# Second pair's token mix placed ahead of the first taps, more tap copies on ScalarE, values by transposes, and a new order of the last norms

## Chip, cores and metric

The kernel runs on one core of a Trainium2 chip. The metric is device time in microseconds (us), the median of several executions. TensorE (PE) multiplies matrices, VectorE (DVE) and ScalarE (ACT) work element by element, GpSimd (POOL) does a few side products, and the SyncE queue (SP) issues the DMAs. Lines such as L924 are lines of the kernel before.

## What is computed

The input x is 32 images of 32 channels by 16 times by 25 joints, so 400 tokens of 32 channels for each image. The reference does three things in a row:

```python
# 1. graph convolution and temporal branches
x = concat(x[:, :h], x[:, h:] @ A_flat); x = concat(x[:, :h] @ A_intra, x[:, h:] @ A_inter)
y = relu(bn(Wgc @ (x + x @ An)))                     # h = 16 channels, An from A_learned
b1, b2 = bn(tconv(relu(bn(Wb @ y)), 5 taps, dilation 1 or 2))
b3, b4 = bn(maxpool3(relu(bn(Wb3 @ y)))), bn(Wb4 @ y)
t = relu(concat(b1, b2, b3, b4) + res)               # tokens
# 2. attention over the 400 tokens of an image, on ln(t)
Q, K, V = rotated, entangled and plain projections
t = t + softmax(exp(-(q2 + k2 - 2 * Q @ K.T))) @ V
# 3. recurrent part on ln(t)
Wx = batchnorm(ln(t) @ W.T);  y_t = sigmoid(Wx_t + y_(t-1) @ V.T), 400 steps;  t = t + y
```

## The kernel before

All 128 partitions hold four images of 32 channels, a *group*. There are G = 8 groups, worked in PAIRS = 4 pairs; `par` is the member of a pair, 0 or 1. Each engine has its own program written out by hand, in the order in which it runs, and they meet at semaphores. A stage that stands later in one engine's text cannot run earlier on it, whatever is ready.

The first stage of a pair i goes through these steps. `mix_v(i)` on TensorE (L900) mixes joints, 16 small products for each group, from the token layout `xk` into a PSUM bank; it needs the tokens that SP loads (`load_tokens(i + 1)` is issued as soon as `mix_v(i)` has ended). VectorE copies the bank (`y_copy`, L630), TensorE mixes channels (`mix_c`, L910), ScalarE applies the ReLU (L379), TensorE makes the four branches (`branches`, L915), and ScalarE writes them to `zp` (L383, 96 partitions with ReLU, then 32 partitions plain, which gives `plain_ready`). The temporal taps need shifted copies of `zp`: eight copies of 32 partitions by 400 for each group, four for branch 1 and four for branch 2. VectorE makes six (L643, in `tap_inputs`, beside the two maxima of the pool, L638 and L647), ScalarE makes the two of `ACT_TAPS` (L393). `taps` on TensorE adds two products on them (L924) and one on `zp` itself (L928). VectorE adds x (`add_x`, L653) and ScalarE ends with a ReLU into `t0` (L401, `t0_ready`).

The second stage of pair i is the first norm and the projections: `center` (L938), square (L407), `variance` (L946), inverse root (L412, L416), `norm` (L661), `project_kq` (L951, L952), `value_products` (L957 and L960) and `entropies` (L973). `value_products` turns the normed tokens of a group, `xl`, so that tokens lie on partitions: three products of 128 by 128 with the identity as moving operand, and four small ones for the last 16 tokens (columns of 32, one for each image). ScalarE copies the result to `vst`. In the loop over pairs TensorE runs the second stage of pair i and the first stage of pair i + 1 interleaved, in the order `mix_v(i+1)`, `center(i)`, `mix_c(i+1)`, `variance(i)`, `branches(i+1)`, `project_kq(i)`, then for each member `value_products` and `taps(i+1)`, then `entropies(i)`. Ahead of the loop stand three products of constants (L993, L994, L995), `branches(0)` and `taps(0)`. The last pair's second stage (with L986 for the entropies) lies among the first scores.

An fp32 product shows as two passes in the trace, so L924 x4 is two products.

Then comes the attention, one group after another, with exponentials on ScalarE (inner, L475 and L481, and outer, L488 and L494) and scores and value products on TensorE. Each group ends with a second norm: `center2` (L1082), square, `variance2` (L1088), log and exponential of `norm2` (L510, L513), `project2` (L1097 on TensorE, L738 on VectorE) and `stats` (L744). For the last three groups, G - 3 to G - 1 (5, 6 and 7), ScalarE takes the squares too (L503). After L744 of group 7 follow the sums of the batch norm (L773, L775), small products (L1161, L1162), bank primings and fills, and the recurrence (L1169 with the sigmoids of L569), then the output.

## Time and profile before

| | us |
|---|---|
| median of 3 executions | 210.53 (210.19 to 210.53) |
| the profiled execution | 211.11 |
| its span on the core | 209.3 |
| TensorE busy in the span | 187.4 |
| ScalarE busy | 162.2 |
| VectorE busy | 112.3 |

The profiled execution is 1.8 us longer than its span, and 0.6 us longer than the median. Busy shares are means over stages. The chain of waits follows the work that ended last back in time and says which engine the end waited for at each moment. All times below count from the start of the span.

### The profile page before, as it was taken

The page shows a single profiled execution, that of the slowest core. Times are in us where ns is not written, and L with a number is a line of the kernel's source. Part 1 is how long each engine was busy: PE and PEld are TensorE (multiplying, and loading weights), DVE is VectorE, ACT ScalarE, POOL GpSimd, SP SyncE. Part 2 cuts the span into 40 slices and gives each one's busy share as a digit, 9 for nine tenths or more (in the row PEclk, how much of TensorE's full clock was granted, in tenths as well). Part 3 has the DMA queues.
Part 4 walks back from the last instruction along what each step waited for, and adds up shares of the span by engine and source line. Part 5 has one row for each costly group of instructions (what it writes and reads, how often), then busy time and mean ns, then how long its engine had stood idle before and what let it go on. Part 6 is the DMA issues. An engine that isn't in the chain of part 4 may idle for free.

```text
span 209.3 us, 3337 instructions
## 1 busy us (share of the span) xinstructions
PE 187.4 (90%) x1244; PEld 94.6 (45%) x1244; DVE 112.3 (54%) x212; ACT 162.2 (77%) x266; POOL 21.9 (10%) x35
## 2 busy tenths in 40 slices
PE   6795999999999998997989989999999999299950
PEld 6772555564654643442233323332333345178840
DVE  0437819725932942510155486657655733876990
ACT  3129279969969989999999989999999956287740
POOL 7000000160043016062000000000000000000000
PEclk9998899999999999999999999999999999969995
DMA  6960020020000000000121111111111000000026
GB/s 170 355 203 23 3 80 0 2 81 27 1 0 24 6 0 20 10 0 0 42 59 55 30 50 32 42 39 44 39 39 41 5 0 0 0 0 0 3 74 244
DMA packets 6137, 9.65 MB, mean 46 GB/s; under 512 B 776, under 2 KB 5064, under 8 KB 5992
## 3 DMA queue, kind: packets, MB, share of 16 engines
q1 hardware_dynamic: 6120, 9.42, 14.4%
q8 instruction: 11, 0.18, 0.3%
q14 instruction: 6, 0.05, 0.1%
HBM read 6.14 MB, written 3.28 MB: 45 GB/s over the span
## 4 chain that ended last, share of the span: by engine, by line
PE 68%; DVE 12%; ACT 7%; DMA 7%; issue 3%; SPq 1%; DVEq 0%
PE ps L1021 6%; PE ps L924 6%; PE ps L1048 6%; PE ps L1169 4%; PE ps L900 3%; PE ps L951 3%; PE ps L938 3%; PE ps L928 3%; PE ps L957 3%; PE ps L910 3%; PE ps L1082 3%; PE ps L952 3%; DVE arena L711 3%; DMA scaled<-us 3%; PE ps L1055 2%
## 5 line engine op out<-in xcount | busy, mean ns | idle before, releaser
L475 ACT ACTIVATE arena<-ps 128x1600 f32<-128x1600 f32 x24 | 36.0, 1500 | 3.2 <-PE ps L1025 3.2
L488 ACT ACTIVATE arena<-arena 128x1600 f32<-128x1600 f32 x24 | 36.8, 1534 | 0.0
L711 DVE RECIPROCAL arena<-sums 128x400 f32<-128x400 f32 x6 | 15.9, 2653 | 19.7 <-DMA sums<-scaled 19.7
L1021 PE MATMUL ps<-qf,kf 32*128 32x400 f32 x192 | 22.9, 546 | 2.2 <-ACT arena L475 1.9
L1048 PE MATMUL ps<-arena,vst 128*32 128x400 f32 x192 | 20.7, 510 | 0.0
L643 DVE COPY arena<-arena 32x400 f32<-32x400 f32 x48 | 17.2, 358 | 0.9
L1169 PE MATMUL ps<-yb,cst 128*128 128x120 f32 (+1 forms) x102 | 15.8, 293 | 0.3 <-DVE yb L800 0.2
L924 PE MATMUL ps<-arena,cst 128*128 128x400 f32 x32 | 13.8, 559 | 2.3 <-DVE arena L643 2.3
L1021 PEld LDWEIGHTS ps<-qf,kf 32*128 32x128 f32 x192 | 7.6, 182 | 16.9 <-issue 12.3
L1169 PEld LDWEIGHTS ps<-yb,cst 128*128 128x128 f32 x102 | 13.9, 195 | 2.4 <-issue 0.6
L661 DVE TENSOR_TENSOR arena<-ps,arena 128x400 f32<-128x400 f32 x8 | 4.2, 570 | 19.8 <-ACT arena L416 19.8
L569 ACT ACTIVATE yb<-ps 128x120 f32<-128x120 f32 (+1 forms) x51 | 11.7, 259 | 4.1 <-PE ps L1169 2.3
L379 ACT ACTIVATE arena<-ps,small 128x400 f32<-128x400 f32 x8 | 5.4, 684 | 8.4 <-PE ps L910 8.4
L383 ACT ACTIVATE arena<-ps,small 96x400 f32<-96x400 f32 (+1 forms) x16 | 10.5, 675 | 0.9 <-PE ps L915 0.7
L704 DVE COPY us<-ps 128x400 f32<-128x400 f32 x8 | 4.6, 572 | 12.1 <-PE ps L1055 12.1
L350 POOL TENSOR_TENSOR vt<-vst,cst 128x128 f32<-128x128 f32 x8 | 3.5, 452 | 64.4 <-ACT vst L429 56.4
L401 ACT ACTIVATE t<-arena,small 128x400 f32<-128x400 f32 x8 | 5.0, 628 | 6.1 <-DVE arena L653 6.0
L1048 PEld LDWEIGHTS ps<-arena,vst 128*32 128x32 f32 x192 | 4.0, 108 | 12.6 <-issue 9.2
L792 DVE TENSOR_SCALAR ps<-ul,small 128x480 f32<-128x480 f32 (+4 forms) x15 | 8.8, 656 | 1.5 <-ACT yb L569 1.5
L951 PE MATMUL ps<-arena,prep 128*128 128x400 f32 x16 | 7.1, 525 | 2.0 <-DVE arena L661 2.0
L924 PEld LDWEIGHTS ps<-arena,cst 128*128 128x128 f32 x32 | 5.8, 200 | 6.5 <-issue 3.3
L393 ACT COPY arena<-arena 32x400 f32<-32x400 f32 x16 | 8.4, 522 | 0.3
(172 smaller groups left out, 343.7 us busy)
## 6 DMA issues: line engine op xcount, KB each, us to landing
arena<-x_tok SPq DMA_DIRECT2D x4, 400.0 KB
t<-x SPq DMA_DIRECT2D x1, 1600.0 KB, 11.8
scaled<-us SPq DMA_DIRECT2D x6, 200.0 KB, 1.9
sums<-scaled SPq DMA_DIRECT2D x24, 50.0 KB, 2.0
out<-kf SPq DMA_DIRECT2D x2, 600.0 KB, 3.7
cst<-consts SPq DMA_DIRECT2D x1, 1104.0 KB, 8.1
de<-arena SPq DMA_DIRECT2D x4, 100.0 KB, 1.7
out<-kf SPq DMA_DIRECT2D x1, 400.0 KB, 5.1
```

The source lines that it names most:

```text
L383: return nc.scalar.activation(zp[par][lo:hi, PAD:PAD + N], ps[lo:hi, 2 * par, 0:N], f, bias=bn_h2[lo:hi, S_Z:S_Z + 1], scale=bn_s2[lo:hi, ...
L475: nc.scalar.activation(prob[g % 2][:, NB * q:NB * q + NB, :], ps[:, 0:NB, 0:N], ACT.Exp, scale=2.0).then_inc(e1_done, 1)
L488: nc.scalar.activation(p, p, ACT.Exp).then_inc(p_ready, 1)
L569: nc.scalar.activation(y_part(h, s + 1), step_slot(h, place(sweep, s)), ACT.Sigmoid).then_inc(y_ok[h], 1)
L643: last = nc.vector.tensor_copy(*tap_input(par, j, k))
L711: nc.vector.reciprocal(rden, sums[:, :]).then_inc(rden_ready, 1)
L792: nc.vector.tensor_scalar(step_slot(h, place(sweep, lo), hi - lo).rearrange("p (s n) -> p s n", s=hi - lo), ul[:, lo:hi, CHAINS[h][0]:CHAI ...
L924: mm_(ps[:, 2 * par + 1, 0:N], cst[:, o + P * j:o + P * j + P], tap_in[par][j], start=(j == 0), stop=False)
L951: mm_(ps[:, 4 + 2 * par, 0:N], aq[:, 1, :], xl[par], start=True, stop=True)
L1021: mm_(ps[:, b, 0:N], kf[C * b:C * b + C, g, P * q:P * q + P], qf[C * b:C * b + C, g, :], start=True, stop=False)
L1048: mm_(ps[C * b:C * b + C, PV_BANK, 0:N], vst[:, g, NB * k + b, :], prob[g % 2][:, NB * k + b, :], start=(k == 0), stop=False, skip_group_c ...
L1169: mm_(step_slot(h, place(sweep, s)), c_("vT"), y_part(h, s), start=False, stop=True, skip_group_check=True).then_inc(pre[h], 1)
```

## The change

Four things change. First, `mix_v(1)` is issued right after `branches(0)`, ahead of `taps(0)`. Its results go to banks 5 and 7 (`mixed_bank`), because banks 0 and 2 still hold the branches of pair 0. To free banks 5 to 7, the three products of constants all go to bank 4, and VectorE copies all three ahead of the first tap copies; `y_copy(1)` moves to just behind `add_x(0)`. Three waits come with it on TensorE (`wc_ready` ahead of the first centering, `y0_ready` ahead of the first variance, `plain_ready` ahead of the second pair's branches, where before the second token mix had it). Second, for pair 0 ScalarE makes three tap copies of branch 2 for group 0 and four for group 1, and VectorE five and four in all. Third, the three large products of `value_products` are issued by `nc.tensor.transpose` with the same operands; the four small ones stay products. Fourth, ScalarE's log and exponential for group 5 come ahead of the square of group 7.

```diff
+        FIRST_ACT_TAPS = ((1, 2, 3), (0, 1, 2, 3))
+        def act_taps(i, par):
+            return FIRST_ACT_TAPS[par] if i == 0 else ACT_TAPS
+        def mixed_bank(i, par):
+            return 5 + 2 * par if i == 1 else 2 * par
...
-                    for k in ACT_TAPS:
+                    for k in act_taps(i, par):
                         last = nc.scalar.copy(*tap_input(par, 1, k))
...
-            for g in range(G - 3, G):
-                norm2(g, 0)
-            for g in range(G - 3, G):
+            norm2(G - 3, 0)
+            norm2(G - 2, 0)
+            for step in range(1, 3):
+                norm2(G - 3, step)
+            norm2(G - 1, 0)
+            for g in range(G - 2, G):
                 for step in range(1, 3):
                     norm2(g, step)
...
+                    mine = [[tap_input(par, j, k) for k in range(len(OUTER)) if j == 0 or k not in act_taps(i, par)]
+                            for j in range(2)]
+                    for stack in mine:
+                        for dst, src in stack:
+                            last = nc.vector.tensor_copy(dst, src)
+                        if stack:
+                            last.then_inc(u_ready, 1 if mine[1] else 2)
...
-            nc.vector.tensor_copy(aq[:, 0, :], ps[:, 6, 0:P])
-            nc.vector.tensor_copy(aq[:, 1, :], ps[:, 7, 0:P]).then_inc(prep_done, 1)
+            dve.wait_ge(wc_done, 1)
+            nc.vector.tensor_copy(aq[:, 0, :], ps[:, 4, 0:P])
+            nc.vector.tensor_copy(aq[:, 1, :], ps[:, 4, P:2 * P]).then_inc(prep_done, 1)
+            nc.vector.tensor_copy(wc[:, :], ps[:, 4, 2 * P:3 * P]).then_inc(wc_ready, 1)
             tap_inputs(0)
-            dve.wait_ge(wc_done, 1)
-            nc.vector.tensor_copy(wc[:, :], ps[:, 5, 0:P]).then_inc(wc_ready, 1)
             dve.wait_ge(x_in, 16)
             add_x(0)
+            y_copy(1)
...
                 for k in range(FULL):
-                    mm_(ps[:, bank, P * k:P * k + P], xl[g % 2][:, P * k:P * k + P], c_("ident"),
-                        start=True, stop=True, skip_group_check=True)
+                    nc.tensor.transpose(ps[:, bank, P * k:P * k + P], xl[g % 2][:, P * k:P * k + P], c_("ident"))
...
-            mm_(ps[:, 5, 0:P], c_("center"), c_("wT"), start=True, stop=True).then_inc(wc_done, 1)
+            mm_(ps[:, 4, 2 * P:3 * P], c_("center"), c_("wT"), start=True, stop=True,
+                skip_group_check=True).then_inc(wc_done, 1)
...
             branches(0)
+            mix_v(1)
             pe.wait_ge(prep_done, 1)
             taps(0)
             for i in range(PAIRS - 1):
-                mix_v(i + 1)
+                if i:
+                    mix_v(i + 1)
                 center(i)
```

TensorE from the first branches to the first centering, before (L915 branches, L924 and L928 taps, L900 token mix, L938 centering):

```order
L915 MATMUL ps<-arena,cst 128x400 [waits y_ready] x2
L924 MATMUL ps<-arena,cst 128x400 [waits u_ready,prep_done]
L924 MATMUL ps<-arena,cst 128x400 [waits u_act,u_ready]
L928 MATMUL ps<-arena,cst 128x400 [waits plain_ready,pooled]
L924 MATMUL ps<-arena,cst 128x400 [waits u_ready]
L924 MATMUL ps<-arena,cst 128x400 [waits u_act,u_ready]
L928 MATMUL ps<-arena,cst 128x400 [waits plain_ready,pooled]
L900 MATMUL ps<-prep,arena 64x100 [waits plain_ready,x_tok_in]
L900 MATMUL ps<-prep,arena 64x100 x7
L900 MATMUL ps<-prep,arena 64x100 [waits plain_ready]
L900 MATMUL ps<-prep,arena 64x100 x7
L938 MATMUL ps<-t,cst 128x400 [waits t0_ready] x2
```

The same engine and place in the changed kernel (L933 branches, L916 token mix, L942 and L946 taps, L958 centering):

```order
L933 MATMUL ps<-arena,cst 128x400 [waits y_ready] x2
L916 MATMUL ps<-prep,arena 64x100 [waits x_tok_in]
L916 MATMUL ps<-prep,arena 64x100 x15
L942 MATMUL ps<-arena,cst 128x400 [waits u_ready,prep_done]
L942 MATMUL ps<-arena,cst 128x400 [waits u_act,u_ready]
L946 MATMUL ps<-arena,cst 128x400 [waits plain_ready,pooled]
L942 MATMUL ps<-arena,cst 128x400 [waits u_ready]
L942 MATMUL ps<-arena,cst 128x400 [waits u_act,u_ready]
L946 MATMUL ps<-arena,cst 128x400 [waits plain_ready,pooled]
L958 MATMUL ps<-t,cst 128x400 [waits wc_ready,t0_ready] x2
```

The 16 products of the second token mix moved from behind the last taps to ahead of the first ones, and they wait for the tokens alone.

ScalarE at the first taps, before (L393 tap copies, L383 the writes of the branches, L401 the last ReLU):

```order
L383 ACTIVATE arena<-ps,small 96x400 [waits branched] x2
L393 COPY arena<-arena 32x400 [waits zp_ready]
L393 COPY arena<-arena 32x400
L383 ACTIVATE arena<-ps,small 32x400
L393 COPY arena<-arena 32x400 [waits zp_ready]
L393 COPY arena<-arena 32x400
L383 ACTIVATE arena<-ps,small 32x400
L401 ACTIVATE t<-arena,small 128x400 [waits ts_ready] x2
```

The same place in the changed kernel (L402, L392 and L410 are these):

```order
L392 ACTIVATE arena<-ps,small 96x400 [waits branched] x2
L402 COPY arena<-arena 32x400 [waits zp_ready]
L402 COPY arena<-arena 32x400 x2
L392 ACTIVATE arena<-ps,small 32x400
L402 COPY arena<-arena 32x400 [waits zp_ready]
L402 COPY arena<-arena 32x400 x3
L392 ACTIVATE arena<-ps,small 32x400
L410 ACTIVATE t<-arena,small 128x400 [waits ts_ready] x2
```

One copy is added ahead of the first plain write and two ahead of the second.

ScalarE at the last three norms, before (L503 squares of groups 5, 6 and 7, L510 log, L513 exponential):

```order
L503 ACTIVATE sq1<-ps 128x400 [waits var2_done,centered2]
L503 ACTIVATE arena<-ps 128x400 [waits centered2]
L503 ACTIVATE sums<-ps 128x400 [waits centered2]
L510 ACTIVATE arena<-ps,cst 128x400 [waits var2_done]
L513 ACTIVATE arena<-arena 128x400 [waits ln2_ready]
L510 ACTIVATE prep<-ps,cst 128x400 [waits u2_ready,var2_done]
L513 ACTIVATE prep<-prep 128x400 [waits ln2_ready]
L510 ACTIVATE arena<-ps,cst 128x400 [waits var2_done]
L513 ACTIVATE arena<-arena 128x400 [waits ln2_ready]
```

The same place in the changed kernel (L512 squares, L519 log, L522 exponential):

```order
L512 ACTIVATE sq1<-ps 128x400 [waits var2_done,centered2]
L512 ACTIVATE arena<-ps 128x400 [waits centered2]
L519 ACTIVATE arena<-ps,cst 128x400 [waits var2_done]
L522 ACTIVATE arena<-arena 128x400 [waits ln2_ready]
L512 ACTIVATE sums<-ps 128x400 [waits centered2]
L519 ACTIVATE prep<-ps,cst 128x400 [waits u2_ready,var2_done]
L522 ACTIVATE prep<-prep 128x400 [waits ln2_ready]
L519 ACTIVATE arena<-ps,cst 128x400 [waits var2_done]
L522 ACTIVATE arena<-arena 128x400 [waits ln2_ready]
```

Log and exponential of group 5 moved ahead of the square of group 7, which is the one written to `sums`.

## Rows read from the trace of the kernel before

**Rows 1.** The page: the shares of the chain by engine.

```profile
PE 68%; DVE 12%; ACT 7%; DMA 7%; issue 3%; SPq 1%; DVEq 0%
```

**Rows 2.** Timeline, first taps: start, length (us), engine, line, out<-in, count, idle before.

```profile
17.19 2.23 DVE L643 COPY arena<-arena 32x400 f32<-32x400 f32 x6
17.25 1.06 ACT L393 COPY arena<-arena 32x400 f32<-32x400 f32 x2
18.33 0.68 ACT L383 ACTIVATE arena<-ps,small 32x400 f32<-32x400 f32 x1
...
18.81 2.68 PE L924 MATMUL ps<-arena,cst 128*128 128x400 f32 x4 [2.30 <-DVE arena L643]
...
20.54 2.23 DVE L643 COPY arena<-arena 32x400 f32<-32x400 f32 x6
...
23.93 0.83 PE L928 MATMUL ps<-arena,cst 128*128 128x400 f32 x2
...
24.70 1.59 PE L900 MATMUL ps<-prep,arena 100*64 100x100 f32 x32
...
25.48 0.63 ACT L401 ACTIVATE t<-arena,small 128x400 f32<-128x400 f32 x1 [0.46 <-DVE arena L653]
...
26.22 1.61 PE L938 MATMUL ps<-t,cst 128*128 128x400 f32 x4
```

**Rows 3.** Windows: us, busy time of five engines, TensorE clock, DMA share, GB/s.

```profile
7.00:8.00 1.00, 1.00 (x7) 0.92 (x6) 0.70 (x4) 0.00 (x0) 0.00 (x0) 1.00 0.97 404
...
19.00:20.00 1.00, 1.00 (x3) 0.41 (x3) 0.95 (x4) 0.96 (x3) 0.00 (x0) 0.57 0.00 0
```

**Rows 4.** Chain of waits, first turn of the pair loop: start, length (us), what.

```profile
35.19 0.72 PE ps L957 x6
...
38.33 0.67 PE ps L957 x6
...
40.73 0.67 PE ps L928 x2
```

**Rows 5.** Timeline, ScalarE after the last pair, before the second inner exponential.

```profile
91.88 1.50 ACT L475 ACTIVATE arena<-ps 128x1600 f32<-128x1600 f32 x1 [0.28 <-PE ps L1025]
```

**Rows 6.** Timeline, the last three norms.

```profile
173.77 0.83 PE L1088 MATMUL ps<-sq,cst 128*128 128x400 f32 x2
...
175.31 0.50 ACT L503 ACTIVATE sums<-ps 128x400 f32<-128x400 f32 x1 [0.84 <-PE ps L1082]
...
175.71 0.59 ACT L510 ACTIVATE arena<-ps,cst 128x400 f32<-128x400 f32 x1
...
176.33 0.54 ACT L513 ACTIVATE arena<-arena 128x400 f32<-128x400 f32 x1
...
176.45 0.83 PE L1088 MATMUL ps<-sums,cst 128*128 128x400 f32 x2
...
176.97 0.87 DVE L738 TENSOR_TENSOR ul<-ps,arena 128x400 f32<-128x400 f32 x1 [3.35 <-ACT arena L513]
...
179.74 0.84 DVE L738 TENSOR_TENSOR ul<-ps,arena 128x400 f32<-128x400 f32 x1
...
181.90 0.30 PEld L1161 LDWEIGHTS ps<-cst 128*128 128x128 f32 x2 [4.58 <-DVE small L775]
```

**Rows 7.** Windows, the same columns as Rows 3, after the last norms.

```profile
183.00:184.00 1.00, 1.00 (x4) 0.40 (x3) 0.34 (x2) 0.95 (x3) 0.00 (x0) 0.50 0.00 0
```

**Rows 8.** Windows, columns as in Rows 3, where the second token load has ended.

```profile
16.60:17.00 0.40, 0.00 (x0) 0.00 (x0) 0.40 (x1) 0.40 (x1) 0.00 (x0) 1.00 0.00 0
```

**Rows 9.** Timeline, an earlier gap of TensorE.

```profile
6.42 0.65 PE L875 MATMUL ps<-prep 100*100 100x100 f32 x2 [1.80 <-DVE prep L609]
```

**Rows 10.** Timeline, the last pool maximum of VectorE in that turn.

```profile
38.91 0.57 DVE L647 TENSOR_TENSOR arena<-arena 32x400 f32<-32x400 f32 x1
```

**Rows 11.** Chain of waits near the end: two passes with 2 moving columns.

```profile
182.29 0.22 PE ps L1162 x2
```

**Rows 12.** TensorE groups by form: count, busy us, mean ns of one, idle before.

```profile
L1111 PE MATMUL ps<-cst,rest 128*128 128x128 f32 x2 | 0.5, 326 | 0.0
```

More of the change, by code:

```diff
@@ L629, in y_copy @@
                     dve.wait_ge(v_mixed, 2 * i + par + 1)
-                    nc.vector.tensor_copy(y0[par], ps[:, 2 * par, 0:N]).then_inc(y0_ready, 1)
+                    nc.vector.tensor_copy(y0[par], ps[:, mixed_bank(i, par), 0:N]).then_inc(y0_ready, 1)
             def tap_inputs(i):
@@ L639, in tap_inputs @@
                                             z[64:96, PAD + V:PAD + V + N], ALU.max).then_inc(mx_ready, 1)
-                    for j in range(2):
-                        for k in range(len(OUTER)):
-                            if j == 0 or k not in ACT_TAPS:
-                                last = nc.vector.tensor_copy(*tap_input(par, j, k))
-                        last.then_inc(u_ready, 1)
+                    mine = [[tap_input(par, j, k) for k in range(len(OUTER)) if j == 0 or k not in act_taps(i, par)]
[5 more added lines that the diff above has]
+                            last.then_inc(u_ready, 1 if mine[1] else 2)
                     dve.wait_ge(mx_ready, g + 1)
@@ L679, in _ @@
             for i in range(PAIRS - 1):
-                y_copy(i + 1)
+                if i:
+                    y_copy(i + 1)
                 norm(i)
@@ L892, in mix_v @@
                 for par in range(2):
-                    if i > 0:
+                    if i > 1:
                         pe.wait_ge(plain_ready, 2 * i + par - 1)
@@ L899, in mix_v @@
                             o = P * tt + NB * CH * h
-                            last = mm_(ps[NB * CH * h:NB * CH * (h + 1), 2 * par, MT * tt:MT * tt + MT],
+                            last = mm_(ps[NB * CH * h:NB * CH * (h + 1), mixed_bank(i, par), MT * tt:MT * tt + MT],
                                        xk[par][0:MT, o:o + NB * CH], mlo[:, h, :], start=True, stop=True,
@@ L914, in branches @@
                     pe.wait_ge(y_ready, 2 * i + par + 1)
+                    if i == 1:
+                        pe.wait_ge(plain_ready, par + 1)
                     mm_(ps[:, 2 * par, 0:N], c_("branch"), y4[par], start=True, stop=True).then_inc(branched, 1)
@@ L937, in center @@
                         pe.wait_ge(k1_ready, g - 1)
+                    else:
+                        pe.wait_ge(wc_ready, 1)
                     mm_(ps[:, 4 + 2 * par, 0:N], c_("center"), at(t0, g), start=True, stop=True).then_inc(centered, 1)
@@ L945, in variance @@
                         pe.wait_ge(es_ready, g - 1)
+                    else:
+                        pe.wait_ge(y0_ready, 2 + par + 1)
                     mm_(ps[:, 5 + 2 * par, 0:N], c_("mean"), sq[par], start=True, stop=True).then_inc(var_done, 1)
@@ L956, in value_products @@
                 for k in range(FULL):
-                    mm_(ps[:, bank, P * k:P * k + P], xl[g % 2][:, P * k:P * k + P], c_("ident"),
-                        start=True, stop=True, skip_group_check=True)
+                    nc.tensor.transpose(ps[:, bank, P * k:P * k + P], xl[g % 2][:, P * k:P * k + P], c_("ident"))
                 for b in range(NB):
-                    last = mm_(ps[C * b:C * b + C, bank, P * FULL:P * FULL + C], xl[g % 2][:, N - C:N],
-                               c_("ident")[:, C * b:C * b + C], start=True, stop=True, skip_group_check=True)
+                    o = slice(C * b, C * b + C)
+                    last = mm_(ps[o, bank, P * FULL:P * FULL + C], xl[g % 2][:, N - C:N],
+                               c_("ident")[:, o], start=True, stop=True, skip_group_check=True)
                 last.then_inc(v_done, 1)
@@ L992, in _ @@
             mix_c(0)
-            mm_(ps[:, 6, 0:P], c_("rotT"), c_("wqT"), start=True, stop=True).then_inc(pe_c, 1)
-            mm_(ps[:, 7, 0:P], c_("entT"), c_("wkT"), start=True, stop=True).then_inc(pe_c, 1)
-            mm_(ps[:, 5, 0:P], c_("center"), c_("wT"), start=True, stop=True).then_inc(wc_done, 1)
+            mm_(ps[:, 4, 2 * P:3 * P], c_("center"), c_("wT"), start=True, stop=True,
+                skip_group_check=True).then_inc(wc_done, 1)
+            mm_(ps[:, 4, 0:P], c_("rotT"), c_("wqT"), start=True, stop=True,
+                skip_group_check=True).then_inc(pe_c, 1)
+            mm_(ps[:, 4, P:2 * P], c_("entT"), c_("wkT"), start=True, stop=True,
+                skip_group_check=True).then_inc(pe_c, 1)
             branches(0)
+            mix_v(1)
             pe.wait_ge(prep_done, 1)
@@ L999, in _ @@
             for i in range(PAIRS - 1):
-                mix_v(i + 1)
+                if i:
+                    mix_v(i + 1)
                 center(i)
```

## The prediction, made before the changed kernel was run

> **What bounds the kernel now.** I read the page first, for the chain's shares: TensorE holds 68% of the chain, VectorE 12%, ScalarE 7% [rows 1]. So the question in each stage is what TensorE's queue waits for, and how long it is. Then I read the three places of the change in the timeline, with the chain beside it.
>
> At the first taps the chain leaves TensorE. It has nothing to do for 2.30 us, from 16.51 until the fourth tap copy of VectorE is there at 18.81 [rows 2]. Soon after, its granted clock falls from 1.00 to 0.50: the stretch from 19 to 20 us has a mean of 0.57 [rows 3]. That is the lower level, 1.2 GHz in place of 2.4. The first two L924, four passes, last 2.68 us [rows 2]; a pass of this shape takes 0.335 at full clock (L928, two passes in 0.67 [rows 4]), so four would take 1.34. Behind the taps stands the second token mix, starting at 24.70, and only then the centering at 26.22 [rows 2].
>
> In the loop over pairs the chain is one row of TensorE work from the first projection to the entropies. `value_products` is on it twice for each turn, 0.67 to 0.72 us for the three large products (six passes, 0.112 each) [rows 4]. Once the loop is over this ends: ahead of the inner exponential at 91.88 ScalarE was idle for only 0.28 us [rows 5].
>
> At the end VectorE waits 3.35 us for the roots of group 5 (176.33 plus 0.54) and then works through L738 and L744 of the three groups without a gap that matters, at 176.97, some 1.4 us later and 179.74 [rows 6]. ScalarE squares group 7 at 175.31 before it turns to group 5 at 175.71, although the variance of group 5 (L1088, from 173.77) was done at 174.60 [rows 6]. TensorE then waits until 181.90 for the batch statistics [rows 6], and its clock is at 0.50 in the stretch from 183 on [rows 7].
>
> **The token mix and the tap copies.** `mix_v(1)` costs 1.59 us at 24.70 [rows 2], and moves into the gap that begins at 16.51. It needs its tokens there. Their load ran out before 16.60: the stretch from 16.60 to 17.00 has no DMA traffic [rows 8]. So it runs from 16.6 to 18.1 and ends ahead of 18.81. Were the tokens 0.7 us later, it would begin to push the taps. Bank 4 takes the constants; VectorE's three copies of them lie before the tap inputs, where it waits for ScalarE anyway. The copy of the third cost 0.3 us behind the tap inputs and is hidden now. SP has the next token load behind this one; it is issued some 8 us earlier, at the end of `mix_v(1)`, with no other transfer between the two in its queue.
>
> Tap copies: VectorE takes 0.372 each (2.23 for six), ScalarE 0.53 (1.06 for two) and 0.68 for the plain write [rows 2]. Group 0: VectorE's fourth copy is unchanged, so the first L924 still starts at 18.81. Its fifth ends at 19.05 and the pool at 19.65. ScalarE's three end at 17.25 + 1.59 = 18.84, the plain write at 19.52. With TensorE at full clock the taps are 2.01 us (three times 0.67), from 18.81 to 20.82, and wait for none of these. Group 1: VectorE's copies start one copy earlier than at 20.54 [rows 2], at 20.17, and four end at 21.66. ScalarE's four run from 19.54 to 21.66, its plain write ends at 22.36. TensorE runs L924 twice from 21.8 to 23.14 and L928 from 23.14, where the pool (22.24) and the plain write are ready. Before it started at 23.93. From the start of that L928 to the end of the ReLU into `t0` it was 25.48 + 0.63 - 23.93 = 2.18 us [rows 2], which gives 25.32, and 0.1 us more until TensorE starts: the second centering at 25.4. Before, both centerings ran from 26.22, the second from 26.89. **Gain 1.5 us**, and all that follows hangs on it: the channel mix needs `y_copy(1)`, which ends at about 25.8 for group 3 and is earlier for group 2, so it comes just in time. The three added waits are for things done by then (`wc_ready` by 16.0, `plain_ready` by 22.4, `y0_ready` by 25.8); behind them on TensorE stand the centering, the branches and the variance, and ScalarE waits for these.
>
> This takes TensorE's clock as staying at 2.4 GHz. The new gaps are 0.7 us and 1.0 us, and a gap of 1.80 us at 6.42 [rows 9] left it at 1.00 in the stretch from 7 to 8 us [rows 3]. Not all of the 1.5 needs the clock: with full clock in the kernel before, its last L928 would have started once the pool of group 1 was done at 23.4, and the gain would be 0.9. With the clock low in the changed one, the gain is about 0.8.
>
> **Values by transposes.** Three fp32 products are six passes. No row shows a transpose. If it goes as one pass, there are three. What such a pass costs: a 128 by 128 pass is 0.112, and two passes with only 2 moving columns still took 0.22, 0.11 each [rows 11], so the load of 128 weight columns alone holds this pace. I take 0.112, as it is the nearest row: 0.34 for three, 0.33 less for each group. Bounds: nothing saved, if a transpose is two passes or must wait for the array to drain; and at the other side 0.67 saved, the whole time. Six groups lie on the chain in the loop, two in each turn. What is late next is VectorE: L928 of the second group needs its pool maximum, done at 38.91 + 0.57 = 39.48 [rows 10], and starts at 40.73 [rows 4]. That leaves 1.2 us for each turn, against 0.67 wanted. **Gain 6 x 0.33 = 2.0 us**, bounds 0 and 3 x 1.2 = 3.6. For the last pair ScalarE is busy all along, and what TensorE saves is worth no more than the 0.28 us of [rows 5]: **0.3 us**.
>
> The Trainium skill, TensorE: Matmul & The Clock Gate, section Terms, calls transposes in this mode four times faster for fp32; by that estimate three would take 0.17 us and the gain in the loop would be 3.0 us. The same page, Part 4: PE-mode transpose, has 275 ns for one in a kernel; by that figure three take 0.83 us and the loop loses 1.0 us. No row here tells them apart.
>
> **The last norms.** Log and exponential of group 5 start when its variance is there, at 174.63. They took 1.16 us from the start of L510 to the end of L513 (175.71 to 176.87 [rows 6]), so the root is done at 175.79 and L738 can start at 175.9, in place of 176.97. The square of group 7 slides from 175.31 to 175.7 and ends at 176.2. Its variance product started at 176.45 [rows 6], behind others in TensorE's queue, so this slide is covered; it would cost only past 0.2 us more. Group 6 follows with its root at 177.25, group 7 waits for its variance (176.45 + 0.83) and has its root 1.16 us later, at 178.45. VectorE's pitch is 1.4 and 1.37: L738 at 175.9, 177.3 and 178.7, where the last was at 179.74. **Gain 1.0 us.** TensorE's gap before the statistics gets shorter, from 3.9 to 2.9 us. The half-clock stretch that follows it covers some first steps of the recurrence; that could give or take 0.3 us, and I take nothing.
>
> **Sum.** 1.5 + 2.0 + 0.3 + 1.0 = 4.8. The profiled execution of 211.11 us would be 206.3. The median is 0.6 us lower, 210.53, and gives **205.7 us**. A measurement of this kernel can tell about 0.2% from no change.
>
> **Rivals.** *Transposes bring nothing.* The same two passes, or one pass that pays a drain. For it: after the small products, which use 32 columns of the array, the next L924 takes 1.54 on the chain and not 1.34, so a change of mode is not free here. Against it: passes of unlike shapes follow one another without a gap elsewhere. It gives 1.5 + 1.0, so 208.0. If each stood alone, at the 326 ns of L1111 [rows 12], three take 0.98, 0.3 more than now for six groups, and the time is near 209.8.
>
> *Transposes are quicker than a weight load.* Then VectorE's pool sets the end; 3.0 to 3.6 in place of 2.0, and the time is 204.1 to 204.7.
>
> *The clock still falls at the first taps*, or did not fall in the median execution of before: gain 0.8 or 0.9 there, 206.4.
>
> *The clock falls behind the transposes.* This one ends slower. If a transpose does not keep TensorE's clock up, the products and taps of a group, 3.1 us of the chain from 35.19 to 38.33 [rows 4], run at 1.2 GHz and take 6.2. One such group takes more than the 2.5 us that the rest gains, so it decides from the first; with all six it is 18.6 us, and the time 226.6. Against it: the transposes would be 0.34 us in some 3 us, with ordinary products on both sides, and the clock fell only after gaps of 2 us or more. The Trainium skill names this rule in Part 4 of the same page: the full clock does not engage for transposes.
>
> **Chances.** Forecast 0.60. Nothing from the transposes 0.19 (of it 0.03 for the standing-alone case). Quicker ones 0.10. Clock at the taps 0.06. Clock behind transposes 0.05. The range has to reach to 208.1 and down to 204.5. Faster by over 0.2%: 0.94, within 0.2%: 0.01, slower: 0.05.
>
> **What would show it.** The second token mix at 16.6, the first taps at a clock of 1.00 and two L924 in 1.34 to 1.5 us, the second centering at 25.4. Transposes as three passes in a group, with about 0.11 us from one to the next, and a loop turn shorter by 0.67 us. ScalarE's inner exponential with no wait at the place of [rows 5]. The first L738 of the end 1.0 us closer to the last centering. The forecast is wrong if the tokens land after 17.3, if the transposes show six passes or gaps around them, or if the clock shows 0.50 inside the loop.

## The result, and the profile after

| us | changed | before |
|---|---|---|
| median | 205.55 (203.81 to 207.46, 10 executions) | 210.56 (208.26 to 213.03, 10 executions) |
| the profiled execution | 205.84 | 211.11 |
| its span | 204.0 | 209.3 |

The ratio is 0.9759, interval [0.9705, 0.9813]. The kernel is 5.0 us faster. The prediction said 205.7, 4.8 us less. Lines from here on are those of the changed kernel unless "before" stands beside them: L916 token mix, L942 and L946 taps, L958 centering, L979 transposes, L754 the product of `project2` on VectorE, L1188 and L1189 the batch statistics, L1196 the recurrence.

The timeline at the first taps answers to [rows 2].

```profile
15.66 1.51 PE L933 MATMUL ps<-arena,cst 128*128 128x400 f32 x4
...
17.10 1.59 PE L916 MATMUL ps<-prep,arena 100*64 100x100 f32 x32
...
17.92 1.59 ACT L402 COPY arena<-arena 32x400 f32<-32x400 f32 x3
...
19.48 1.58 PE L942 MATMUL ps<-arena,cst 128*128 128x400 f32 x4 [0.78 <-DVE arena L656]
...
20.23 2.13 ACT L402 COPY arena<-arena 32x400 f32<-32x400 f32 x4
...
22.36 1.61 PE L942 MATMUL ps<-arena,cst 128*128 128x400 f32 x4 [0.63 <-DVE arena L656]
...
25.35 0.63 ACT L410 ACTIVATE t<-arena,small 128x400 f32<-128x400 f32 x1 [1.12 <-DVE arena L667]
...
26.03 0.94 PE L958 MATMUL ps<-t,cst 128*128 128x400 f32 x2 [0.72 <-ACT t L410]
```

The gap of 2.30 us is gone; two short ones of 0.78 and 0.63 are left, and the first four passes of the taps take 1.6 us, not 2.68. The windows of the same trace, to be held against [rows 3] and [rows 7]:

```profile
9.00:10.00 1.00, 1.00 (x11) 0.82 (x12) 0.13 (x1) 0.00 (x0) 0.00 (x0) 0.50 1.03 390
...
19.00:20.00 1.00, 0.52 (x2) 0.41 (x3) 0.94 (x3) 0.97 (x2) 0.00 (x0) 1.00 0.26 25
...
183.00:184.00 1.00, 1.00 (x9) 0.94 (x8) 0.00 (x0) 0.83 (x4) 0.00 (x0) 1.00 0.00 0
```

The clock is full at the taps and, in this execution, in the recurrence, but at half from 8 to 15 us. The chain of waits in the first turn of the loop answers to [rows 4]:

```profile
34.33 0.34 PE ps L979 x3
...
36.41 0.67 PE ps L946 x2
37.08 0.33 PE ps L979 x3
...
39.15 0.67 PE ps L946 x2
```

Three passes in place of six, 0.11 us from one to the next, and the last tap starts the moment the one ahead of it ends, so VectorE's pool does not hold it. ScalarE's second inner exponential ([rows 5]) now starts without a wait:

```profile
88.67 1.50 ACT L484 ACTIVATE arena<-ps 128x1600 f32<-128x1600 f32 x1
```

The timeline of the last norms answers to [rows 6]:

```profile
171.23 0.54 ACT L522 ACTIVATE arena<-arena 128x400 f32<-128x400 f32 x1
...
171.68 0.49 ACT L512 ACTIVATE sums<-ps 128x400 f32<-128x400 f32 x1
...
171.87 0.87 DVE L754 TENSOR_TENSOR ul<-ps,arena 128x400 f32<-128x400 f32 x1 [2.28 <-ACT arena L522]
...
174.71 0.84 DVE L754 TENSOR_TENSOR ul<-ps,arena 128x400 f32<-128x400 f32 x1
...
176.87 0.30 PEld L1188 LDWEIGHTS ps<-cst 128*128 128x128 f32 x2 [3.58 <-DVE small L791]
```

VectorE waits 2.28 us in place of 3.35. The page's chain by engine, against [rows 1], shows what is left:

```profile
PE 64%; ACT 17%; DVE 12%; issue 3%; DMA 2%; DVEq 0%
```

**Where the 5.27 us between the two spans went.** Each row is the distance between two starts on TensorE. The first branch product of the kernel before is this row of its timeline:

```profile
15.00 1.51 PE L915 MATMUL ps<-arena,cst 128*128 128x400 f32 x4
```

Where a timeline has both centerings of a pair in one row (before, and runs 1, 2, 4 and 8 below), the second is put 0.67 us, two passes, behind the first. Its own start in the trace of before is 0.11 us later, at 27.00; but to the product behind the centerings (27.67 before, 26.81 after) the gain is 1.52 as well. "Batch statistics" means L1189, the second product there (L1162 before).

| stretch | before | after | gained | forecast |
|---|---|---|---|---|
| start to the first branch product | 15.00 | 15.66 | -0.66 | 0 |
| to the second centering | 11.89 | 10.37 | 1.52 | 1.5 |
| to the last first centering (pair 3) | 50.15 | 48.06 | 2.09 | 2.0 |
| to the second norm of group 0 | 34.30 | 34.04 | 0.26 | 0.3 |
| to the same of group 1 | 11.76 | 10.92 | 0.84 | 0 |
| to the same of group 5 | 48.65 | 48.67 | -0.02 | 0 |
| to the batch statistics | 10.40 | 9.40 | 1.00 | 1.0 |
| to the end of the span | 27.16 | 26.92 | 0.24 | 0 |

The four terms of the forecast add up to 4.87 us. The other four rows were not in its sum and give 0.40 together.

### The profile page after: what moved, and what is told of

Its sections match the earlier page's. It is cut to its first block, busy times and chain, and to the rows that moved or that the text cites. A ratio compares the mean times of both kernels' runs of the same rounds, so it can differ in the third digit from the quotient of the medians.

```text
span 204.0 us, 3295 instructions
## 1 busy us (share of the span) xinstructions
PE 182.1 (89%) x1220; PEld 89.1 (44%) x1220; DVE 111.2 (55%) x209; ACT 163.1 (80%) x269; POOL 22.0 (11%) x35
## 4 chain that ended last, share of the span: by engine, by line
PE 64%; ACT 17%; DVE 12%; issue 3%; DMA 2%; DVEq 0%
PE ps L1048 7%; PE ps L1075 7%; ACT arena L484 5%; PE ps L942 5%; ACT arena L497 4%; PE ps L926 3%; PE ps L1082 3%; PE ps L1196 3%; PE ps L916 3%; PE ps L1109 3%; PE ps L1100 3%; PE ps L958 3%; PE ps L1115 2%; PE ps L1124 2%; PE ps L973 2%
## 5 line engine op out<-in xcount | busy, mean ns | idle before, releaser
L1196 PE MATMUL ps<-yb,cst 128*128 128x120 f32 (+1 forms) x102 | 15.1, 283 | 1.9 <-ACT yb L592 1.1
L656 DVE COPY arena<-arena 32x400 f32<-32x400 f32 x45 | 16.1, 358 | 0.9
L1048 PEld LDWEIGHTS ps<-qf,kf 32*128 32x128 f32 x192 | 7.6, 182 | 17.4 <-issue 12.3
L1196 PEld LDWEIGHTS ps<-yb,cst 128*128 128x128 f32 x102 | 12.9, 189 | 4.1 <-issue 1.9
L942 PE MATMUL ps<-arena,cst 128*128 128x400 f32 x32 | 12.9, 524 | 1.4 <-DVE arena L656 1.4
L720 DVE COPY us<-ps 128x400 f32<-128x400 f32 x8 | 4.6, 574 | 12.4 <-PE ps L1082 12.3
L392 ACT ACTIVATE arena<-ps,small 96x400 f32<-96x400 f32 (+1 forms) x16 | 10.5, 676 | 0.9 <-PE ps L933 0.7
L402 ACT COPY arena<-arena 32x400 f32<-32x400 f32 x19 | 9.9, 523 | 0.3
L1075 PEld LDWEIGHTS ps<-arena,vst 128*32 128x32 f32 x192 | 4.0, 108 | 12.6 <-issue 9.2
L1052 PE MATMUL ps<-eq,ek 6*128 6x400 bf16 x96 | 8.5, 329 | 0.0
L916 PEld LDWEIGHTS ps<-prep,arena 100*64 100x64 f32 x128 | 6.8, 159 | 2.1 <-issue 1.3
```

What stands on the lines that cost most here:

```text
L392: return nc.scalar.activation(zp[par][lo:hi, PAD:PAD + N], ps[lo:hi, 2 * par, 0:N], f, bias=bn_h2[lo:hi, S_Z:S_Z + 1], scale=bn_s2[lo:hi, ...
L656: last = nc.vector.tensor_copy(dst, src)
L916: last = mm_(ps[NB * CH * h:NB * CH * (h + 1), mixed_bank(i, par), MT * tt:MT * tt + MT], xk[par][0:MT, o:o + NB * CH], mlo[:, h, :], star ...
L942: mm_(ps[:, 2 * par + 1, 0:N], cst[:, o + P * j:o + P * j + P], tap_in[par][j], start=(j == 0), stop=False)
L1048: mm_(ps[:, b, 0:N], kf[C * b:C * b + C, g, P * q:P * q + P], qf[C * b:C * b + C, g, :], start=True, stop=False)
L1075: mm_(ps[C * b:C * b + C, PV_BANK, 0:N], vst[:, g, NB * k + b, :], prob[g % 2][:, NB * k + b, :], start=(k == 0), stop=False, skip_group_c ...
```

## Experiments

One hundredth of a ratio is 2.1 us. Executions of one kernel spread over 1 to 5 us here, so the ratios decide little about a single microsecond and the stretches of the traces carry most of the argument.

**1. The transposes alone, in the kernel before.**

```diff
-                    mm_(ps[:, bank, P * k:P * k + P], xl[g % 2][:, P * k:P * k + P], c_("ident"),
-                        start=True, stop=True, skip_group_check=True)
+                    nc.tensor.transpose(ps[:, bank, P * k:P * k + P], xl[g % 2][:, P * k:P * k + P], c_("ident"))
```

> The kernel before, with the three large value products by transposes and nothing else. My theory, one pass of some 0.11 us each: the three take 0.34 us on the chain in place of 0.67, a turn of the pair loop (from one token mix to the next) goes from 17.45 us to about 16.75, and the whole kernel from about 210.5 to 208.3 us. Rival, a drain at each change of mode: turn still 17.4, time 210.5. Rival, a transpose lowers the clock: 0.50 inside the loop and a time above 215 us.

208.31 us against 210.07, 1.8 us less; the ratio of 0.9895 [0.9833, 0.9958] makes it 2.2, interval 0.9 to 3.5. The chain in the loop (L957 are the transposes here):

```profile
33.58 0.34 PE ps L957 x3
...
36.33 0.33 PE ps L957 x3
```

A turn takes 16.71 us, where it took 17.45: 0.74 less for six passes saved, a little more than the 0.67 of six times 0.112. The timeline of the same trace had a surprise at the first taps. L924 waits there as it does before the change, and yet:

```profile
13.72 1.51 PE L915 MATMUL ps<-arena,cst 128*128 128x400 f32 x4
17.54 1.61 PE L924 MATMUL ps<-arena,cst 128*128 128x400 f32 x4 [2.30 <-DVE arena L643]
...
20.79 1.70 PE L924 MATMUL ps<-arena,cst 128*128 128x400 f32 x4 [0.98 <-DVE arena L643]
22.33 0.83 PE L928 MATMUL ps<-arena,cst 128*128 128x400 f32 x2
...
24.62 1.61 PE L938 MATMUL ps<-t,cst 128*128 128x400 f32 x4
```

The very gap of 2.30 us that the prediction held responsible stands there, and the four passes are fast. The stretch from the first branch product to the second centering is 11.57 us with the clock full, and 11.89 where it fell. So the clock's share in the first term is 0.32 us, and not the 0.6 that the prediction gave it.

**2. The order of the last norms alone.**

```diff
-            for g in range(G - 3, G):
-                norm2(g, 0)
-            for g in range(G - 3, G):
+            norm2(G - 3, 0)
+            norm2(G - 2, 0)
+            for step in range(1, 3):
+                norm2(G - 3, step)
+            norm2(G - 1, 0)
+            for g in range(G - 2, G):
```

> The kernel before, with only the new order of the last norms on ScalarE. Theory: from the centering of group 5 on TensorE to the start of the last product with the roots on VectorE it was 8.07 us (171.67 to 179.74) and becomes 7.05; time about 209.5 us. Rival, the square of group 7 that is now late pushes its variance: 7.6 us or more, and a gain of under 0.5 us. The clock behind the last norms may be low or not in either, which is worth 0.3 us or less.

209.44 us, ratio 0.9975 [0.9932, 1.0017]: by the time alone nothing can be told. In the trace the stretch from group 5's centering to the statistics is 9.40 us, as in the changed kernel, and VectorE's wait (L741 here) is 2.28:

```profile
174.43 0.87 DVE L741 TENSOR_TENSOR ul<-ps,arena 128x400 f32<-128x400 f32 x1 [2.28 <-ACT arena L513]
```

From the statistics to the end it took 27.95 us here, 0.8 more than in the trace of before; the clock fell inside the recurrence, at 185.3, and is the likely reason. At the first taps it fell as well, after the same 2.30 us, and the stretch there took 11.9.

**3. The early token mix and the tap copies alone.** All the hunks of the change but the transposes and the norms.

```diff
+        FIRST_ACT_TAPS = ((1, 2, 3), (0, 1, 2, 3))
...
             branches(0)
+            mix_v(1)
             pe.wait_ge(prep_done, 1)
             taps(0)
```

> The changed kernel without transposes and with the old order of the last norms, so the early token mix and the tap copies alone. Theory: from the start of the first branch product to the start of the second centering it was 11.9 us (15.00 to 26.89) and becomes 10.4, with the granted clock at 1.00 through the first taps; time about 209.1 us. Rival, most of it was the clock: in executions where the clock of the kernel before is not low there, the gain is below 0.5 us and the time about 210 us.

209.0 us, ratio 0.9945 [0.9907, 0.9982]: 1.2 us, interval 0.4 to 2.0, and 1.5 lies in it. The stretch from the branch product to the second centering is 10.37 us (14.65 to 25.02), exactly as in the changed kernel, with the clock full (L930 branches, L913 token mix, L955 centering). The profiled execution was the slowest of the twelve, 210.07 us, but not by this stretch.

```profile
14.65 1.51 PE L930 MATMUL ps<-arena,cst 128*128 128x400 f32 x4
16.68 1.59 PE L913 MATMUL ps<-prep,arena 100*64 100x100 f32 x32 [0.52 <-DMA arena<-x_tok]
...
25.02 0.94 PE L955 MATMUL ps<-t,cst 128*128 128x400 f32 x2 [0.72 <-ACT t L410]
```

**4. The gap filled with products nobody needs, in the kernel before.**

```diff
             branches(0)
+            for _ in range(9):
+                mm_(ps[:, 4, 0:P], c_("center"), c_("ident"), start=True, stop=True)
```

> The kernel before, with nine products of 128 by 128 (18 passes, about 2 us) into an unused bank between the first branches and the first taps; their results are not used. It asks what the clock alone is worth there. Theory: the granted clock stays at 1.00 from 19 to 23 us, the last tap product of group 1 then waits for VectorE, and from the first branch product to the second centering it takes 11.3 us in place of 11.9, so the clock is 0.6 of the 1.5 us. Rival, the clock is all of it: 10.4 us. Time about 209.9 us.

212.24 us (207.53 to 212.89), ratio 1.0112 [1.0049, 1.0174]: slower by the median, and yet two of the six executions (207.53 and 209.85) are below or inside the range of the kernel before beside them (207.88 to 211.78), while the other four took 211.66 to 212.89. So a loss isn't settled; there is no gain. The profiled execution was the fastest, with a span of 205.7:

```profile
12.61 1.51 PE L915 MATMUL ps<-arena,cst 128*128 128x400 f32 x4
13.95 2.17 PE L998 MATMUL ps<-cst 128*128 128x128 f32 x18
16.42 1.61 PE L924 MATMUL ps<-arena,cst 128*128 128x400 f32 x4 [0.30 <-DVE arena L643]
```

Here the stretch is 11.56 us with a full clock, the same as in run 1 without the fill. That confirms the price of the clock, 0.3 us: all that a fill can gain here, as it takes no work from elsewhere. Why four executions were so much slower isn't shown. Four of the five that weren't profiled had mean clocks of 0.954 to 0.962; the fifth took 211.66 us at 0.978, so the clock alone doesn't explain them. If the fill itself runs at half clock, its 2.17 us become some 4.3, more than the gap holds, and it pushes the taps. That is argued, not measured.

**5. The changed kernel with the old split of the tap copies.**

```diff
-        FIRST_ACT_TAPS = ((1, 2, 3), (0, 1, 2, 3))
+        FIRST_ACT_TAPS = ((2, 3), (2, 3))
```

> The changed kernel with the tap copies of pair 0 shared out as before (VectorE six, ScalarE two for each group). Theory: VectorE's pool of group 1 is late by 1.1 us, of which TensorE's own work covers most, so from the first branch product to the second centering it takes 10.7 us in place of 10.37, and the time goes up by 0.3 us to about 205.9. Rival, the copies are what the early token mix needs to pay at all: 11.5 us.

207.02 us, ratio 0.9822 [0.9744, 0.9900]. The last ReLU of the first stage:

```profile
15.37 1.51 PE L933 MATMUL ps<-arena,cst 128*128 128x400 f32 x4
...
25.52 0.63 ACT L410 ACTIVATE t<-arena,small 128x400 f32<-128x400 f32 x1 [0.45 <-DVE arena L667]
```

The second `t0` is written at 25.52 plus 0.63, and the second centering follows at 26.2, which is 10.83 after the branch product at 15.37 (10.7 was expected). So of the 1.52 us, the copies bring 0.46, the early mix 0.74 (11.57 to 10.83, with the banks and copies that had to move for it), and the clock 0.32. The split goes by this order: the copies without the early mix were not run. The second L928 or L946 starts 8.61 us behind the first branch product in runs 1 and 5 alike, so the mix did not bring the taps forward; what it saves is its own time between the taps and the centering.

**6. Every transpose twice, in the changed kernel.**

```diff
-                for k in range(FULL):
+                for k in (*range(FULL), *range(FULL)):
```

> The changed kernel with the three transposes of each group issued twice, to the same place, so that the cost of one can be read. Theory, 0.11 us each with nothing around them: a turn of the pair loop goes from 16.71 to about 17.38 us (six more transposes), and the time up by 2.0 us. Rival, part of it is the change of mode and not the transposes: less than 0.3 us for six more. Rival, transposes lower the clock: 0.50 inside the loop now that there are twice as many.

208.19 us (207.12 to 209.48), ratio 0.9958 [0.9911, 1.0005]. The chain:

```profile
33.69 0.66 PE ps L979 x6
...
36.76 0.66 PE ps L979 x6
```

A turn takes 17.38 us against 16.71, so six more passes cost 0.67, 0.112 each. Transposes have one price, whether three or six follow one another, with no drain that three more would share, and with twice as many of them the clock was full in the whole loop. The median is 2.6 us above the changed kernel's 205.55, where 2.0 was expected; the loop itself accounts for 1.86 (49.92 against 48.06 from the second centering of pair 0 to the first of pair 3).

**7. The wait before the batch statistics filled, in the changed kernel.**

```diff
+            for _ in range(12):
+                mm_(ps[:, FILL_BANK, 0:P], c_("ident"), c_("center"), start=True, stop=True)
```

> The changed kernel with twelve products of 128 by 128 (24 passes, about 2.7 us) between TensorE's last product of the norms and the batch statistics, where it waits 2.9 us; their results are not used. Theory: the granted clock stays at 1.00 through the recurrence in every execution, from the second statistics product to the end of the span it is 26.9 us, and the median falls by about 0.5 us against the changed kernel, as without them the clock falls there in part of the executions (that stretch took 27.95 to 28.17 us in three of five traces with a longer wait). Rival, the clock there is worth nothing, same time as the changed kernel.

206.08 us (205.46 to 207.61), ratio 0.9784 [0.9733, 0.9836]: no gain. The fill ran from 174.21 to 177.05, and still the windows of that trace have

```profile
183.00:184.00 1.00, 1.00 (x7) 1.00 (x7) 0.21 (x1) 0.51 (x3) 0.00 (x0) 0.50 0.00 0
```

and the end takes 28.1 us from the statistics. The fall, at 183.01, lies behind a later wait of TensorE, 1.07 us for the first sigmoid, whose table ScalarE loads just then.

**8. The same wait filled with 34 transposes, in the kernel before.**

```diff
+            for _ in range(34):
+                nc.tensor.transpose(ps[:, FILL_BANK, 0:P], c_("center"), c_("ident"))
```

> The kernel before, with 34 transposes of 128 by 128 (about 3.8 us) in TensorE's wait of 3.9 us after the last norms; their results are not used. It asks whether transposes keep the clock up. Without them the clock fell to 0.50 behind this wait in five traces of five. Theory, a transpose counts as a product does: clock 1.00 behind them, and 26.9 us from the second statistics product to the end of the span. Rival, it does not count: the clock falls as behind an empty wait, and the stretch takes 27.1 to 28.2 us.

210.0 us, ratio 0.9972 [0.9936, 1.0009]. Its timeline and one window (L1161 are the transposes):

```profile
177.07 3.88 PE L1161 MATMUL ps<-cst 128*128 128x128 f32 x34
```

```profile
183.00:184.00 1.00, 0.72 (x7) 0.39 (x4) 0.89 (x4) 1.00 (x1) 0.00 (x0) 1.00 0.00 0
```

A string of 3.88 us made of nothing but transposes ends at 180.95, the batch statistics follow at 181.22, and from there the work goes on at full clock to TensorE's last product, at 203.14; the end takes 26.94 us. In the four traces with the same wait of 3.94 us unfilled (before, and runs 1, 3 and 4) the clock fell within it or up to 1.1 us behind it, at 182.98, 177.50, 179.48 and 179.25. The expectation counts five, with run 2; but there the wait was 2.94 us, and the fall came 5.9 us behind it. If transposes counted for nothing, run 8 would be a fifth such case. It is a single trace, and the ordinary products of run 7 did not keep the clock up in theirs, so it speaks against the rival that ended slower without proving the contrary by itself; with run 6 and the loop of the changed kernel, at 1.00 throughout, the rival falls for this kernel. The Trainium skill, TensorE: Matmul & The Clock Gate, Part 4: PE-mode transpose, says that the full clock doesn't engage for transposes; this trace, with 1.00 behind 34 of them, does not agree.

**9 to 12. The starts and the ends of the changed kernel.** Four runs on one chip, beside each other: three more warming products at the start (9), the fill of run 7 with nine more fills in the wait of 1.07 us (10), both (11), and the changed kernel as it is (12).

```diff
-        WARM_FIRST, WARM = 10, 2
+        WARM_FIRST, WARM = 13, 2
...
-FILLS_FIRST = 6
+FILLS_FIRST = 15
```

> The changed kernel with 13 warming products at the start in place of 10, so that TensorE's idle time ahead of L891 is filled. Theory: the start's clock sets the first branch product anywhere from 12.6 to 15.7 us, and more work at the start brings the full clock earlier in most executions; first branch product at 12.6 to 13.7, and the median 0.5 to 1.0 us below that of the changed kernel on this chip. Rival: the three products run at 1.2 GHz and push the graph's products by what the gap doesn't hide; no change or up to 0.5 us more. All that follows the first branch product keeps its length: 10.4 to the second centering, turn 16.71.

> The changed kernel with 12 products of constants in TensorE's wait ahead of the batch sums and 15 fills in place of 6 in the wait of 1.07 us at the start of the recurrence. Theory: the second of these waits is what lets the clock fall in the recurrence; with both filled it stays at 1.00, from the stats product to the end it takes 26.9 us, and the median is 0.5 us below the changed kernel, whose executions end at 26.9 to 28.1. Rival: nine more fills take 1.0 us (0.11 each) and end later than the sigmoid that they cover; then the recurrence starts up to 0.3 us late, and the end is 27.2 or more whatever the clock.

> Both edits of the two runs ahead (13 warming products, 12 products before the batch sums, 15 fills). If they are independent, the sum of both: 1.0 to 1.5 us below the changed kernel on this chip, near 204.3. If the executions only trade one clock fall for another place, no more than 0.3 us below.

> The changed kernel once more, as the measure for the three runs beside it. 205.5 us, ratio to the kernel before 0.976; in single executions a start of the first branch product between 12.6 and 15.7 and an end of 26.9 to 28.1 us from the stats product.

| run | median, us | ratio to before | first branch product | statistics to the end |
|---|---|---|---|---|
| 12, changed | 206.66 (205.83 to 207.68) | 0.9820 [0.9770, 0.9870] | 14.16 | 28.04 |
| 9, warming | 203.86 (203.39 to 204.58) | 0.9689 [0.9644, 0.9734] | 12.82 | 27.15 |
| 10, end fills | 205.83 (204.19 to 206.17) | 0.9768 [0.9719, 0.9817] | 13.79 | 27.03 |
| 11, both | 204.19 (202.97 to 204.79) | 0.9687 [0.9639, 0.9735] | 14.24 | 27.02 |

Run 12 itself came out 1.2 us above the 205.5 expected. Three warming products make the fastest kernel of the study: 2.8 us below the changed one on the same chip, where the ranges of the two don't overlap. It is more than I expected (0.5 to 1.0), and only a part of it is understood. The two traces are 3.2 us apart in their spans: 1.34 at the first branch product, 0.88 behind the statistics, and 1.05 in a stretch in the middle where the edit does nothing. The passes of run 9 are at full clock from L891 on:

```profile
3.75 1.41 PE L885 MATMUL ps<-arena 128*100 128x100 f32 x10
6.04 0.42 PE L891 MATMUL ps<-prep 100*100 100x100 f32 x2 [0.88 <-DVE prep L621]
...
8.99 1.59 PE L916 MATMUL ps<-prep,arena 100*64 100x100 f32 x32
```

But run 11, with the same warming, was at half clock there until about 10 us, its L891 taking 0.66, and reached the branches at 14.24, as late as run 12. So my forecast of 12.6 to 13.7 for this edit held in one trace of two. What it seems to remove is the fall at 8 us that the changed kernel and runs 5, 10 and 12 have (runs 6 and 7, with ten warming products too, had the late rise of run 11). That is argued from eight traces, and not shown for the executions that weren't profiled.

The end fills did what was expected of them: no wait of 1.07 us, the clock full through the recurrence, 27.03 us in place of 28.04. The median is 0.8 lower, with intervals that overlap. Together with the warming they gave nothing more (204.19 against 203.86), so the gains of 2.8 and 0.8 do not add. The 204.3 that was expected for run 11 is met in number, and not for its reason, since the warming alone gave more than that.

The stretch in the middle is where run 12 was slow. Its timeline and a window, around the first scores:

```profile
92.37 0.95 PE L1048 MATMUL ps<-qf,kf 32*128 32x400 f32 x8 [1.61 <-ACT arena L484]
93.15 0.35 PE L1052 MATMUL ps<-eq,ek 6*128 6x400 bf16 x4
93.43 1.38 PE L1075 MATMUL ps<-arena,vst 128*32 128x400 f32 x8
```

```profile
94.00:95.00 1.00, 1.00 (x9) 0.27 (x2) 0.00 (x0) 1.00 (x1) 0.00 (x0) 0.50 0.00 0
```

And the changed kernel's first trace, the same instructions 1.49 us later:

```profile
93.86 0.95 PE L1048 MATMUL ps<-qf,kf 32*128 32x400 f32 x8 [1.61 <-ACT arena L484]
94.64 0.35 PE L1052 MATMUL ps<-eq,ek 6*128 6x400 bf16 x4
94.92 0.88 PE L1075 MATMUL ps<-arena,vst 128*32 128x400 f32 x8
```

One kernel, one wait of 1.61 us, and once the clock falls behind it and once it doesn't. The fall costs 1.4 us: 35.48 against 34.04 from the centering of pair 3 to the second norm of group 0. Runs 7 and 10 have it as well (35.47 and 35.48); runs 1, 5, 9 and 11 had the same wait of 1.61 us without a fall.

## Why the prediction was right, and where its steps missed

**The first taps, 1.5: right in size (1.52), wrong in its parts.** Mix, copies and clock were shown apart: 0.74, 0.46, 0.32. The prediction gave the clock 0.6, since it set a gain of 0.9 against a kernel before with full clock; that gain is 1.2 (11.57 to 10.37, runs 1 and 3). The step that failed is that the last L928 of before, at full clock, would have started with the pool, at 23.4, which is 8.4 us behind the branch product. In run 1 it started 8.61 behind (22.33 less 13.72), in the trace of before 8.93: the four L924 passes ahead of it wait for their copies (0.98 us) and end later than the pool, which was done at 22.10. In the changed kernel the stretch was 10.37 as forecast, with the first taps 3.82 us behind the branch product (forecast 3.81).

**That the tokens would be there at 16.6: missed, and covered.** The prediction took the end of the traffic in [rows 8] for the moment at which the mix can start. In runs 3, 6 and 7, where TensorE waited for the load (0.52, 0.53 and 0.72 us), the traffic ended at 16.05, 16.46 and 16.28 and the mix started at 16.68, 17.06 and 16.92, each time some 0.6 us later. By that the tokens of the trace of before, whose traffic ended at 16.61, were usable at 17.2 only. In the changed kernel's first trace the step was not tested: the branches ended at 17.0 (15.66 and four passes of 0.335), the traffic had ended at 16.16, and the mix followed at 17.10 without a wait. It ended at 18.7, and VectorE's fourth copy let the taps start at 19.48, so 0.78 us of cover was left. The wait was longest in run 9, 0.97 us: there the first taps started 0.2 us late, behind the mix, and the second centering was still 10.37 us behind the branch product.

**That a gap of 1.80 us leaves the clock full: read from a column that doesn't hold there.** It rested on [rows 9] with [rows 3], where the window from 7 to 8 us says 1.00. The lengths say otherwise. Before:

```profile
6.87 0.87 PE L869 MATMUL ps<-arena 128*100 128x100 f32 x4
```

and the same four passes in the changed kernel, twice:

```profile
6.25 0.52 PE L885 MATMUL ps<-arena 128*100 128x100 f32 x4
...
8.56 0.87 PE L885 MATMUL ps<-arena 128*100 128x100 f32 x4
```

The second of these lies where the clock column has fallen to 0.5. So in the trace of before the passes at 6.4 to 7.6 ran at 1.2 GHz under a column that read 1.00: it isn't to be believed ahead of the first change that the trace records, here at 12.3 us. The argument had no force; the conclusion, that gaps of 0.63 and 0.78 us leave the clock full at the taps, was borne out in every trace that has them.

**The transposes, 2.0: right (2.09).** One pass of 0.112, shown by runs 1 and 6. The rival of two passes falls, and so does the one of a time shorter than the weight load. The Trainium skill, TensorE: Matmul & The Clock Gate, section Terms, calls this mode four times faster for fp32, and the estimate from it was 3.0 us; here six passes of 0.112 became three of the same, twice as fast. The other figure of the prediction, 275 ns for one, is near the length of a single transpose in the trace (273 ns), but that is not what one costs in a row: the next starts after 0.112 us. The 2.09 is a little over the 2.0 because the first three products of a turn took 0.72 us ([rows 4]), where the sum had 0.67. VectorE's pool did not become the bound, as its margin of 1.2 us was not used up.

**The last pair, 0.3: right (0.26).** ScalarE's idle 0.28 us is gone. The stretch was 34.30 or 34.31 in all five traces without transposes (before, and runs 2, 3, 4 and 8) and 34.04 to 34.06 in the changed kernel's and in those of runs 5 and 11. In runs 1 and 9 it was 34.64 and 34.43: TensorE waited for VectorE ahead of the second norm (0.53 and 0.32 us), so the gain shows only where that does not come last.

**The last norms, 1.0: right (1.00).** The first L754 is 4.15 us behind group 5's centering (167.72 to 171.87), where it was 5.22. The square of group 7 slid and its variance, at 172.42, had 0.27 us of waiting on the weights' side, which cost nothing further on.

**What was not in the sum: 0.40 in all, from parts that nearly cancel.** The clock at the start (-0.66) sets the first branch product anywhere between 12.61 (run 4) and 15.66 (the changed kernel). The interval from group 0's second norm to group 1's, 11.76 before, was 11.11, 11.56, 11.37 and 10.91 in runs 1 to 4, which don't touch it: the trace of before had a longer wait for a transfer there (4.29 us of VectorE for `sums`, where the changed kernel's had 2.84), so most of the 0.84 belongs to that execution and not to the change. The end I put at plus or minus 0.3; it moves between 26.92 and 28.17, by the clock in the recurrence, so this term was sized too small by a factor of four. The fall in the middle, 1.4 us, I didn't have at all. With these terms outside the sum the forecast of 205.7 against 205.55 is closer than its method earned, and that is luck: the same kernel gave 206.66 in run 12, 3.4 us below the kernel before beside it.

**Still open.** What decides, for one and the same instruction stream, whether the clock falls behind a wait of 1 to 2.3 us; and why three warming products are worth 2.8 us when the start accounts for 1.3.

## What to carry to other kernels

Fill a gap of TensorE with work that stands later in its queue, not with padding: moving the token mix was worth 0.74 us, while nine products nobody needs in the same gap brought no gain (212.24 against 210.07 us in the median). An fp32 product with the identity cost two passes here and a transpose one, and the saving counted in full because TensorE was the bound and the next engine had 1.2 us of room. Where executions of one kernel spread over more than the gain, compare distances between two instructions of the same engine in several traces, and read the clock from the length of a known pass before believing its column.

## What was not expected of the hardware

- Transposes did not bring TensorE's clock down: 1.00 behind 3.88 us of them (run 8, one trace), and 1.00 in a loop with twice as many as it needs (run 6).
- A wait that lowers the clock in one execution leaves it in another: 2.30 us ahead of the first taps (low before and in runs 2 and 8, full in run 1), 1.61 us in the middle (low in runs 7, 10 and 12, full in the changed kernel's first trace and in runs 1, 5, 9 and 11).
- At the start the clock column reads 1.00 over passes of half-clock length, 0.87 us for four where full clock takes 0.52.
- The end of a load's traffic is not when its data can be used: TensorE's mix started 0.60 to 0.64 us behind it in runs 3, 6 and 7.
- Three warming products, which shorten an idle gap of 1.41 us by 0.53, go with a median 2.8 us lower.
